# One query matmul per chunk instead of three, segment sums over 8 chunks, messages multiplied a quad at a time

**Profile.** The page is one execution under the profiler, slowest core; times in us unless marked ns, Lnnn a source line. Parts: engine busy times, 40 slices in busy tenths (PEclk is TensorE's granted clock), DMA queues, the critical chain, the costliest instruction groups (busy, mean ns, idle before and its releaser), DMA issues. The chain is left out here.

```text
span 1524.6 us, 28979 instructions
## 1 busy us (share of the span) xinstructions
PE 1348.6 (88%) x6318; PEld 929.5 (61%) x6318; DVE 1069.9 (70%) x3555; ACT 622.7 (41%) x1370; POOL 689.5 (45%) x707
## 2 busy tenths in 40 slices
PE   0899958999999999999999999999949608999995
PEld 0566635676666766666666676676737505556653
DVE  8777726888888888888888888888836602434543
ACT  0344433555555455555545555555523202221220
POOL 0233343666665666666566666656600060211221
PEclk9999977999999999999999999999979858999998
DMA  9522265777777777777777777778733441453331
GB/s 350 171 102 95 95 165 183 209 215 215 213 210 225 208 205 220 213 216 209 224 205 205 228 210 209 218 216 217 197 98 90 126 165 32 109 146 86 91 92 17
DMA packets 151777, 263.08 MB, mean 173 GB/s; under 512 B 32425, under 2 KB 105975, under 8 KB 151754
## 3 DMA queue, kind: packets, MB, share of 16 engines
q0 software_dynamic: 55840, 134.30, 33.8%
q1 hardware_dynamic: 95914, 128.53, 26.8%
HBM read 213.01 MB, written 51.44 MB: 173 GB/s over the span
## 5 line engine op out<-in xcount | busy, mean ns | idle before, releaser
L679 POOL DMA_INDIRECT f_kv<-kv_table,f_idx x424 | 445.2, 1050 | 262.9 <-DVE f_msg L860 135.1
L727 PE MATMUL bank<-f_w,f_attr 65*128 65x512 f32 x840 | 385.1, 601 | 20.7 <-DMA f_weight<-in_weight 14.7
L727 PEld LDWEIGHTS bank<-f_w,f_attr 65*128 65x128 f32 x840 | 157.3, 192 | 178.4 <-issue 159.3
L770 ACT ACTIVATE f_dkv<-bank 128x512 f32<-128x512 f32 x420 | 227.3, 596 | 37.5 <-PE bank L727 35.6
L758 PE MATMUL bank<-f_msg,f_give 128*128 128x256 f32 x832 | 201.9, 384 | 0.0
L812 DVE TENSOR_TENSOR f_prod<-bank,f_kv 128x512 f32<-128x512 f32 x210 | 139.1, 684 | 54.2 <-DMA f_kv<-kv_table,f_idx 35.0
L860 DVE TENSOR_TENSOR f_msg<-f_kv,f_dkv 128x256 f32<-128x256 f32 x416 | 173.1, 416 | 0.0
L739 PEld LDWEIGHTS bank<-f_window,f_pick 128*128 128x128 bf16 x1260 | 124.1, 99 | 74.5 <-issue 61.2
L758 PEld LDWEIGHTS bank<-f_msg,f_give 128*128 128x128 f32 x832 | 149.8, 190 | 28.4 <-DVE f_msg L860 10.8
L739 PE MATMUL bank<-f_window,f_pick 128*128 128x256 bf16 x1260 | 157.1, 275 | 0.0
L818 DVE CUSTOM_DVE_ANT_0 f_prod<-f_prod,f_dkv 128x256 f32<-128x256 f32 x420 | 153.7, 420 | 0.0
(11 more groups left out here) (198 smaller groups left out, 1930.7 us busy)
## 6 DMA issues: line engine op xcount, KB each, us to landing
f_row<-in_dst_row SPq DMA_DIRECT2D x54, 512.0 KB
f_window<-parts_table SPq DMA_DIRECT2D x106, 192.0 KB, 6.3
x_w<-in_e_w SPq DMA_DIRECT2D x16, 1024.0 KB, 7.8
f_attr<-in_attr SPq DMA_DIRECT2D x54, 260.0 KB
acc<-f_total POOLq DMA_DIRECT2D x106, 128.0 KB
f_kv<-kv_table,f_idx POOLq DMA_INDIRECT x424, 4.0
kv_table<-n_kv SPq DMA_DIRECT2D x26, 256.0 KB, 2.0
r_part<-acc SPq DMA_DIRECT2D x52, 128.0 KB, 2.1
```

The source lines that it names most:

```text
L679: g.indirect_dma_start(kv[:, slot, :], None, kv_table, bass.IndirectOffsetOnAxis(ap=idx[:, (quad // 2) % 2, slot:slot + 1], axis=0))\
L727: nc.tensor.matmul(banks[PROJ_BANKS[n % 4]][:, :], attr[:, (n // HALF) % 2, at:at + P], w[:, :], start=True, stop=True).then_inc(proj_done, 1)
L770: a.activation(dkv[:, n % SLOTS, :], banks[PROJ_BANKS[n % 4]][:, :], ACT.Silu).then_inc(silu_done, 1)
```

**Timings so far.**

- measured time, median of 3: 1524.63 us
- span of the profiled execution, that execution's own time: 1524.6 us
- PE busy in the span: 1348.6 us (88%)
- DVE busy in the span: 1069.9 us (70%)
- ACT busy, POOL busy: 622.7 us, 689.5 us
- stretch 800 to 1000 us, in the edge rounds: PE 200.00 us (988 matmuls), DVE 172.67, ACT 106.35, POOL 126.34, DMA share 0.76
- stretch 735.45 to 768.70 us: PE 33.25 us (167 matmuls), DVE 28.73
- query matmuls (L739): 1260, 157.1 us busy, 275 ns each
- gathers (L679): 424, 445.2 us busy, 1050 ns each
- `give` (L858), `msg` (L860): 416 each, 345 ns and 416 ns
- first multiplication of the gate in the rounds (L852): starts at 240.73 us

**Reference program.**

```python
x_norm = _layernorm(x, ln_g, ln_b)
q = x_norm @ Wq.T + bq
k = x_norm @ Wk.T + bk
v = x_norm @ Wv.T + bv
dk = jax.nn.silu(edge_attr @ Wdk.T + bdk)
dv = jax.nn.silu(edge_attr @ Wdv.T + bdv)
attn = jnp.sum(q[dst] * k[src] * dk, axis=1)
attn = jax.nn.silu(attn) * _cosine_cutoff(edge_weight)
msg = v[src] * dv * attn[:, None]
agg = jax.ops.segment_sum(msg, dst, num_segments=x.shape[0])
out = agg @ Wo.T + bo
```

**Patch.** The window of a quad holds 42 node rows instead of 128, and the three bf16 parts of a row lie on three neighbouring partitions (126 in all), so that one matmul picks a chunk's queries. The sums of 8 chunks are accumulated in one PSUM bank, copied out once and added to the table over 96 rows; a wait for the copy stands only ahead of the first of the 8. The four `msg` of a quad are one instruction behind the four `give`, which are 96 wide, and are signalled once. The gathered rows have 16 slots instead of 8, all node numbers are loaded once, and GpSimd copies four at a time for the gathers. The last round is written out by itself, without the spare quad that followed it. The first stage makes the flags for the narrower windows with more small operations. GpSimd makes `count`, on which VectorE waits, behind the first sixteen gathers.

```diff
 KE = R + 1
 HALF = CH // 2
 SLOTS = 8
+PARTS = 3
+WIN = P // PARTS
+SPAN8 = 96
...
+        own.link(d.tensor_copy(base[:, :], self.bank[:, 0:GROUPS]))
         own.link(d.tensor_copy(v["base_i"][:, :], self.bank[:, 0:GROUPS]))
         own.link(d.tensor_reduce(widest[:, :], self.bank[:, GROUPS:2 * GROUPS], AX.X, ALU.max))
-        own.link(d.tensor_scalar(v["near_flag"][:, :], widest[:, :], float(P), None, ALU.is_lt))
-        own.link(d.tensor_scalar(v["far_flag"][:, :], widest[:, :], float(P), None, ALU.is_ge))
+
+        own.link(d.tensor_tensor(high[:, :], self.bank[:, GROUPS:2 * GROUPS], base[:, :], ALU.add))
+        own.link(d.tensor_reduce(base8[:, :], base[:, :].rearrange("p (o c) -> p o c", c=2), AX.X, ALU.min))
+        own.link(d.tensor_copy(v["base8_i"][:, :], base8[:, :]))
+        own.link(d.tensor_reduce(high[:, 0:OCTS], high[:, :].rearrange("p (o c) -> p o c", c=2), AX.X, ALU.max))
+        own.link(d.tensor_tensor(high[:, 0:OCTS], high[:, 0:OCTS], base8[:, :], ALU.subtract))
+        own.link(d.tensor_reduce(self.wide8[:, :], high[:, 0:OCTS], AX.X, ALU.max))
+        own.link(d.tensor_scalar(flags[:, 0:1], widest[:, :], float(WIN), None, ALU.is_lt))
+        own.link(d.tensor_scalar(flags[:, 1:2], self.wide8[:, :], float(SPAN8), flags[:, 0:1], ALU.is_lt, ALU.mult))
+        own.link(d.tensor_copy(v["near_flag"][:, :], flags[:, 1:2]))
+        own.link(d.tensor_scalar(v["far_flag"][:, :], flags[:, 1:2], 0.0, None, ALU.is_equal))
 
     def tensor(self, t):
         t.wait_ge(self.diag_ready, 1)
...
-        idx = b("idx", [P, 2, HALF], i32)
+        idx_all, idx = b("idx_all", [P, ALLC], i32), b("idx", [P, CH], i32)
         attr = b("attr", [KE, 2, HALF * P])
         row = b("row", [P, 2, HALF * P], i32)
-        window = b("window", [P, 2, PARTS, D], bf16)
+        window = b("window", [P, 2, D], bf16)
...
-        count = b("count", [P, P])
-        kv, dkv, msg = b("kv", [P, SLOTS, 2 * D]), b("dkv", [P, SLOTS, 2 * D]), b("msg", [P, SLOTS, D])
+        count = b("count", [P, SPAN8])
+        kv, dkv, msg = b("kv", [P, CH, 2 * D]), b("dkv", [P, SLOTS, 2 * D]), b("msg", [P, SLOTS, D])
...
-        SILU0, MSG0, Q0, PROD0, SUM0, TOT0 = 4, SLOTS, 2 * QUAD, QUAD // 2, 2, 2
+        SILU0, MSG0, Q0, PROD0, SUM0, TOT0 = 4, 2, 2 * QUAD, QUAD // 2, 2, 1
+
+        def rounds(eng, body):
+
+            with eng.Fori(0, ROUNDS - 1) as r:
+                body(r)
+            body(ROUNDS - 1, last=True)
...
-                sp.dma_start(window[:, par, :, :], parts_table[bass.ds(first, P), :].rearrange("p (a c) -> p a c", a=PARTS))\
+                sp.dma_start(window[0:KW, par, :], parts_table[bass.ds(first, WIN), :].rearrange("p (a c) -> (p a) c", a=PARTS))\
...
+                sp.dma_start(idx_all[:, :].rearrange("p (i c) -> p i c", c=CH), v["src"].rearrange("i p c -> p i c")).then_inc(once, 16)
                 load(0, 0)
                 sp.dma_start(w[:, :], v["w_edge"]).then_inc(once, 16)
+                sp.dma_start(lane[:, :], v["lane"]).then_inc(once, 16)
...
-            def gather(quad, j):
-                slot = (quad % 2) * QUAD + j
-                g.indirect_dma_start(kv[:, slot, :], None, kv_table,
-                                     bass.IndirectOffsetOnAxis(ap=idx[:, (quad // 2) % 2, slot:slot + 1], axis=0))\
-                 .then_inc(rows_in[slot], 16)
+            def gathers(quad):
+                for slot in range(quad * QUAD, (quad + 1) * QUAD):
+                    g.indirect_dma_start(kv[:, slot, :], None, kv_table,
+                                         bass.IndirectOffsetOnAxis(ap=idx[:, slot:slot + 1], axis=0))\
+                     .then_inc(rows_in[slot], 16)
 
             with g.If(g.value_load(v["near_flag"][0:1, 0:1], min_val=0, max_val=1)):
-                g.iota(lane[:, :], [[1, 1]], base=0, channel_multiplier=1,
-                       allow_small_or_imprecise_dtypes=True).then_inc(made, 1)
-                g.iota(count[:, :], [[1, P]], base=0, channel_multiplier=0,
+                g.wait_ge(once, 80)
+                own = Own(g, p_own)
+                own.link(g.tensor_copy(idx[:, :], idx_all[:, 0:CH]))
+                for quad in range(QUADS):
+                    gathers(quad)
+                g.iota(count[:, :], [[1, SPAN8]], base=0, channel_multiplier=0,
...
+                def body(r, last=False):
                     for quad in range(QUADS):
-                        if quad % 2 == 0:
-
-                            g.wait_ge(half_in[1 - quad // 2], r * 48 + 48 * (1 + quad // 2))
+                        if quad % 2:
+                            first = g.value_load(base8_i[0:1, bass.ds(r * (QUADS // 2) + quad // 2, 1)], min_val=0, max_val=ROWS - P)
+                        if not last:
+                            mine = Own(g, p_own, 1 + quad, QUADS, r)
+
+                            g.wait_ge(msg_done, r * QUADS + (quad + 1 + MSG0))
                             g.sem_inc(tick, 1)
-                        for j in range(QUAD):
-
-                            g.wait_ge(msg_done, r * CH + (quad * QUAD + j + 1 + MSG0))
+                            mine.link(g.tensor_copy(idx[:, quad * QUAD:(quad + 1) * QUAD],
+                                                    idx_all[:, bass.ds(r * CH + (CH + quad * QUAD), QUAD)]))
                             g.sem_inc(tick, 1)
-                            gather(quad + 2, j)
-                        g.wait_ge(total_ready, r * QUADS + (quad + 1 + TOT0))
-                        first = g.value_load(base_i[0:1, bass.ds(r * QUADS + quad, 1)], min_val=0, max_val=ROWS - P)
-                        g.sem_inc(tick, 1)
-                        g.dma_start(acc[quad % 2][bass.ds(first, P), :], total[:, quad % 2, :], accum_op=ALU.add)\
-                         .then_inc(added[quad % 2], 16)
+                            gathers(quad)
+                        if quad % 2:
+                            g.wait_ge(total_ready, r * (QUADS // 2) + (quad // 2 + 1 + TOT0))
+                            g.sem_inc(tick, 1)
+                            g.dma_start(acc[quad // 2][bass.ds(first, SPAN8), :], total[0:SPAN8, quad // 2, :], accum_op=ALU.add)\
+                             .then_inc(added[quad // 2], 16)
+
+                rounds(g, body)
...
-                    for part in range(PARTS):
-                        last = nc.tensor.matmul(banks[2 + j // 2][:, (j % 2) * D:(j % 2 + 1) * D], pick[:, quad % 2, j * P:(j + 1) * P],
-                                                window[:, quad % 2, part, :], start=(part == 0), stop=(part == PARTS - 1))
-                    last.then_inc(q_done, 1)
+                    nc.tensor.matmul(banks[2 + j // 2][:, (j % 2) * D:(j % 2 + 1) * D], pick[0:KW, quad % 2, j * P:(j + 1) * P],
+                                     window[0:KW, quad % 2, :], start=True, stop=True).then_inc(q_done, 1)
...
-                t.wait_ge(once, 48)
+                t.wait_ge(once, 80)
                 project(0, 0)
                 queries(0, 0)
                 t.wait_ge(mixer.weights_in, 80)
-                with t.Fori(0, ROUNDS) as r:
+
+                def body(r, last=False):
                     for quad in range(QUADS):
-                        project(r, quad + 1)
-                        queries(r, quad + 1)
+                        if not (last and quad == QUADS - 1):
+                            project(r, quad + 1)
+                            queries(r, quad + 1)
                         mixer.tensor(t, r, 2 * quad)
 
-                        t.wait_ge(total_ready, r * QUADS + (quad + 1 + TOT0 - 1))
+                        if quad % 2 == 0:
+                            t.wait_ge(total_ready, r * (QUADS // 2) + (quad // 2 + TOT0))
+                        t.wait_ge(msg_done, r * QUADS + (quad + 1 + MSG0))
                         for j in range(QUAD):
                             n = quad * QUAD + j
-                            t.wait_ge(msg_done, r * CH + (n + 1 + MSG0))
-                            last = nc.tensor.matmul(banks[4][:, 0:D], give[:, n % SLOTS, :], msg[:, n % SLOTS, :],
-                                                    start=(j == 0), stop=(j == QUAD - 1))
-                        last.then_inc(sum_done, 1)
+                            last_ = nc.tensor.matmul(banks[4][:, 0:D], give[:, n % SLOTS, :], msg[:, n % SLOTS, :],
+                                                     start=(n % SLOTS == 0), stop=(n % SLOTS == SLOTS - 1))
+                        last_.then_inc(sum_done, 1)
                         mixer.tensor(t, r, 2 * quad + 1)
+
+                rounds(t, body)
...
-                        a.wait_ge(sum_done, r * QUADS + (quad + 1 + SUM0))
-
-                        a.wait_ge(added[quad % 2], r * 32 + 16 * (quad // 2 + 1))
-                        a.activation(total[:, quad % 2, :], banks[4][:, 0:D], ACT.Copy).then_inc(total_ready, 1)
+                        if quad % 2:
+                            a.wait_ge(sum_done, r * QUADS + (quad + 1 + SUM0))
+
```

(104 more changed lines are left out.)

27 lines of the change are left out of this document (12 added, 15 removed).

**Estimate beforehand.** A ring through VectorE and TensorE, 32.8 or perhaps 32.6 us a round against 33.2, was taken as the bound. 1524.6 - 13 + 14 + 1.5 - 8 = 1519 us; predicted 1518, range 1500 to 1531.

**Outcome.** Slower: a run takes 2.0% more time than it did.

The kernel takes 1555.26 us after the change (median of four runs, 1554.77 to 1559.05), against 1524.59 us for the kernel before beside it: a ratio of 1.0204, 95% interval 1.0187 to 1.0221. It is 31 us slower, where 1518 us was forecast.

The account below looks back on a forecast made before the run.

Parts of the forecast that it names:

- a ring of waits: Edge-stage rounds, through VectorE and TensorE: 32.8, perhaps 32.6 us against 33.2, so 0.5 us saved a round, 13 in all.
- some 3 us a round: TensorE in each round after the change: idle time that the prediction expected beside the ring.
- TensorE's part of it: Sums, eight short mixer groups (5.3 us), a projection (3.5) and half the queries (0.4): about 9.2 us.
- The worst case that was named: Ring gives nothing, as whole-quad waits eat VectorE's saving, and start costs 18 us: about 1533 us; slower had chance 0.20.
- the 3.5 us a round: TensorE: 32 of 48 query matmuls leave a round, 0.87 us a quad; alone 91 us over 26 rounds, not expected to arrive.
- VectorE's part: From the first product of quad 0 to the last message of quad 2: 24.6 us before, 23.6 after.
- The messages per quad: VectorE: one wide multiply and narrower gives save about 0.34 us a quad; TensorE must wait for the whole quad.
- The start: Start of the edge stage: VectorE starts near 248 us instead of 222.03, partly hidden until 237.6; 14 us charged.
- the flags: Eight more small operations on the flags: 1.5 us charged.
- the further strided load: Ahead of the iota at the start, with sixteen gathers of about 1.25 us each: about 5 us.
- The end: Spare quad and its gathers go, and the register load before the last transfer is out of the way: 8 us back.

**Why the prediction was wrong.**

**The main cause: behind a gap of 1.85 us in TensorE's work its clock halves.** The work of the rounds falls into quads of four chunks of edges, four quads to a round. After the change TensorE reaches the sums of quad 2 before the quad's single message instruction has ended, and waits 1.85 us. In 18 of 24 rounds the granted clock falls at the end of that wait or just behind it, from 2.4 to 1.2 GHz: the eight passes of the sums take 3.1 to 3.7 us instead of 2.0, and such a round takes 34.3 to 34.6 us, while the other six take 32.5 to 32.8. Four matmuls whose result nobody reads, put into that gap, brought the kernel from 1555.3 to 1527.6 us and the clock in the rounds to 1.00. Over the 24 rounds the clock is worth 28.7 us (816.72 against 787.98 with the gap filled), as much as the whole loss between the two profiled executions, 28.9 us: the other parts nearly cancel, with 9.2 us lost at the start, 8.8 gained in the 24 rounds at full clock and 0.2 gained at the end. The Trainium skill, "TensorE: Matmul & The Clock Gate", Part 1, says that "the default state is throttled, and activity releases the throttle". The runs agree in so far as the sums took at most 1.99 us in every round where added matmuls filled the gap, and 3.49 us behind the open one; why the clock stayed up in six rounds with the same gap is not shown.

**The step that failed.** The prediction added up a ring of waits, from the first product of quad 0 on VectorE through the sums of quad 2 on TensorE to the next first product, and saw that TensorE would be idle for some 3 us a round (34.49 - 31.65 = 2.84 was measured). It gave that idle time no price. But behind the gap come sums, mixer and projection, which are in the ring: TensorE's part of it was put at 9.2 us, took 9.26 us where the clock stayed up, and 10.75 us where it had fallen. The missing term was +1.2 us on the mean round (34.03 against 32.83). The worst case that was named, a ring that gives nothing and a start that costs the full 18 us, left out the clock too. Its terms also add up to 1524.6 + 18 + 1.5 - 8 = 1536 us and not to the 1533 given, and the range, which ended at 1531, held neither.

**The ring itself was right.** The prediction held that of the 3.5 us a round by which TensorE's work shrinks, only 0.5 would arrive, because first product, three quads on VectorE, sums, mixer and projection form a ring of 32.6 to 32.8 us. With the clock kept up a round took 32.83 us against 33.20 before. VectorE's part, from the first product to the last message of quad 2, was expected at 23.6 us and took 23.5. Tripling the query matmuls again, at full clock, gave 33.79 us: two thirds of these matmuls are worth 0.96 us a round here and not 3.5.

**The messages per quad were taken for a small saving.** The prediction took 0.34 us a quad off VectorE and let TensorE wait for the last message instead of the first. VectorE gained 0.28 us: the give and message instructions of a quad now span 2.10 us (710.70 to 712.80), where they took 2.38 before. With messages made and signalled chunk by chunk again the kernel took 1509.0 us, 1.1% faster than before the change. The wait for the whole quad costs 0.68 us a round at full clock (32.83 against 32.15), and without it the clock stays up: with messages by the chunk the idle time came in pieces of up to 0.72 us, 1.4 us a round instead of 2.8, and the clock was 1.00. The rest of the change as a whole is a gain.

**The start.** A charge of 14 us, and 1.5 us for the flags, was forecast. The first gate multiplication came 13.0 us later, and 3.7 us came back in the first round: 9.2 us in all, 6 us less than charged. The mechanism was right: VectorE waited until 243.48 for the iota behind sixteen gathers, which took the 20 us that were counted for them. Mis-sized was the further strided load, put at about 5 us: the last of the one-time loads, for which the gathers waited, was in at 222.68 us, 0.65 us later than VectorE started before (222.03). The charge itself is more than its own rows give, 248 - 237.6 = 10.4 us and not 14, and what the rest was for is not said. Moving the iota forward gave nothing that can be told from noise in the whole (1554.7 against 1555.3 us), and the next wait, for the mixer's data until 243.4, lies close behind.

**The end.** The forecast was 8 us back. The last round without its spare quad gave 5.8 us, but the stretch behind the last operation on x grew by 5.6 us, most of it between that operation and the next stage's first load (16.3 against 12.0 us). The register load ahead of the last transfer did get out of the way: that transfer was issued with the last operation on x (1132.53 against 1132.57) and not 2.04 us behind it (1111.30 against 1109.26), but the next stage did not start earlier for it. Running all rounds in the loop left the gap at 15.8 us, so the written-out round doesn't cause it. No run shows what does. This term was wrong too, and it hides inside the larger loss. With the gap filled and the clock restored the profiled execution took 1525.4 us, 6.4 over the forecast sum of 1519: the end accounts for +6.8 (-1.2 instead of -8), the 24 rounds for +4.2 (-8.8, where -13 was forecast for all 26), the start with the first round for -4.6 (+10.9 instead of +15.5).

**What to carry to other kernels.**

When work is taken from an engine that was never idle, ask where its idle time will open and how long the piece is, not only how much idle time there will be: here one wait of 1.85 us ahead of work on the critical ring cost 1.2 us a round through the clock, more than the 0.96 us that the removed matmuls were worth. The runs with shorter pieces kept the clock, but they also had less idle time in all; no run separates the two. Merging signals (one for four chunks) saves instructions on the producer but makes the consumer wait for the last piece; here the fine signal was the better one, since the consumer was next on the ring. And when matmuls of an unchanged shape show a longer mean (384 to 424 ns here), look at the granted clock before looking for another cause.

**What the runs showed of the hardware that was not expected.**

In the kernel after, the clock fell behind waits of 1.84 to 1.92 us in 18 of 24 rounds, and not in the other six, whose waits were 1.85 or 1.86 us: neither the length of the wait nor the instructions ahead of it tell the two kinds apart. It did not always fall within the wait. It fell between 0.4 us before the sums began (at 371.26, sums at 371.69 us) and 0.7 us after (at 610.19, sums at 609.45 us), so that in some rounds the first passes still ran at full speed.

It did not fall behind waits of 0.99, 0.72 or 0.57 us in any of the 24 rounds, nor behind those of 1.42 and 1.43 us in the first and the last round of the kernel after; but it fell once behind 1.49 us, in the first round of the kernel with all rounds in the loop.

It was back at full speed between 3.0 and 4.2 us behind the beginning of the sums. In most rounds that is about where the sums end, and the mixer's groups behind them start 0.45 us apart as they do without a fall. Where it fell late it took in the first of these groups too: in the round with sums at 438.81 us they start at 441.73, 442.59 and 443.20 us, 0.86 and 0.61 us apart.
